# Other lags and orders in a software pipeline of five engines, and a variance combined on GpSimd

## The edit

`layer` takes one list of stages, and runs two steps more. All five lists get other lags and another order. VectorE's `add_mlp` is split, so that the statistics (`p_stats`) are a stage of their own. In attention items VectorE no longer aggregates the six statistics of a row into mean and variance; GpSimd combines the two halves (means of even and odd elements, and their sums of squares) into four times the variance, scaled by 4/C with 4 EPS, so that the root comes out halved; the factor 2 is folded into the weights `wqf`.

```diff
-        def layer(attn_stages, mlp_stages):
-            for step in range(ITEMS + 6):
-                for fn, lag, kinds in attn_stages + mlp_stages:
+        def layer(*stages):
+            for step in range(ITEMS + 8):
+                for fn, lag, kinds in stages:
                     k = step - lag
                     if 0 <= k < ITEMS and is_attn(k) in kinds:
                         fn(k, k % NG, k % 2)
...
             def z_rstd(k, n, u):
                 after(pool, "z_z", k - 2)
                 after(pool, "z_stats", k)
-                own(pool.tensor_scalar(ve[0][u][:], mv[0][u][:, :, 1], EPS, None, ALU.add))
+                if is_attn(k):
+                    mean_e, square_e, mean_o, square_o = (bn6[0][u][:, :, i] for i in (1, 2, 4, 5))
+                    own.do(pool.tensor_tensor(nm[0][u][:], mean_e, mean_o, ALU.subtract))
+                    own(pool.tensor_tensor(ve[0][u][:], square_e, square_o, ALU.add))
+                    own.do(pool.tensor_tensor(nm[0][u][:], nm[0][u][:], nm[0][u][:], ALU.mult))
+                    own(pool.tensor_scalar(ve[0][u][:], ve[0][u][:], 4.0 / C, 4.0 * EPS, ALU.mult, ALU.add))
+                    own(pool.tensor_tensor(ve[0][u][:], ve[0][u][:], nm[0][u][:], ALU.add))
+                else:
+                    own(pool.tensor_scalar(ve[0][u][:], mv[0][u][:, :, 1], EPS, None, ALU.add))
                 pool.tensor_tensor(rs[0][u][:], ve[0][u][:], mhalf[:], ALU.pow).then_inc(S("z_rstd"), 1)
...
-            layer([(z_rstd, 0, EACH)],
-                  [(stage_sums, 3, MLP), (lambda k, n, u: ln_rstd(pool, own, "p", 1, turn(k), n, u), 4, MLP)])
+            layer((lambda k, n, u: ln_rstd(pool, own, "p", 1, turn(k), n, u), 5, MLP), (z_rstd, 0, EACH),
+                  (stage_sums, 2, MLP))
...
-            own.do(dve.tensor_copy(wqf[:], bank[4][:, C:2 * C]))
+            own.do(tsc(wqf[:], bank[4][:, C:2 * C], 2.0, None, ALU.mult))
...
             def z_stats(k, n, u):
                 if is_attn(k) and k >= NG:
                     after(dve, "p_turned", turn(k) - NG)
-                ln_stats(dve, own, "z", 0, k, n, u, slots)
+                after(dve, "z_rstd", k - 2)
+                if not is_attn(k):
+                    return ln_stats(dve, own, "z", 0, k, n, u, slots)
+                for q in range(TPG):
+                    last = dve.bn_stats(bn6[0][u][:, q], one(slots, n * TPG + q))
+                last.then_inc(S("z_stats"), 1)
...
                 tt(group(slots, n), bank4(4 + u), tile4(3, u), ALU.add).then_inc(S("mlp_added"), 1)
+
+            def p_stats(k, n, u):
                 after(dve, "mlp_added", turn(k))
                 ln_stats(dve, own, "p", 1, turn(k), n, u, slots)
...
-            layer([(update, 4, ATTN)],
-                  [(affine, 5, MLP), (z_stats, 0, EACH), (attn, 3, ATTN), (add_mlp, 4, MLP), (attn_max, 2, ATTN)])
+            layer((p_stats, 5, MLP), (z_stats, 0, EACH), (affine, 6, MLP), (attn, 6, ATTN), (update, 7, ATTN),
+                  (add_mlp, 4, MLP), (attn_max, 4, ATTN))
...
-            layer([(attn_exp, 3, ATTN)],
-                  [(gelu, 3, MLP), (keep_z, 2, EACH), (z_scale, 1, EACH), (p_scale, 4, MLP)])
+            layer((gelu, 3, MLP), (keep_z, 2, EACH), (attn_exp, 4, ATTN), (z_scale, 0, EACH), (p_scale, 4, MLP))
...
-            layer([(attn_logits, 2, ATTN), (updates, 3, ATTN)],
-                  [(mlp, 3, MLP), (mlp_hidden, 2, MLP),
-                   (lambda k, n, u: ln_turn(pe, "z", k, n, u, ring[0][u], bank[u]), 1, EACH)])
+            layer((attn_logits, 3, ATTN), (mlp, 3, MLP), (mlp_hidden, 2, MLP),
+                  (lambda k, n, u: ln_turn(pe, "z", k, n, u, ring[0][u], bank[u]), 1, EACH), (updates, 5, ATTN))
```

## The program it belongs to

```python
x_in = _ln(x, lnkv_g, lnkv_b)
k = x_in @ wk + bk
v = x_in @ wv + bv
slots = q_mu + jnp.exp(q_logsig) * noise
for _ in range(T):                                  # T = 3
    prev = slots
    q = _ln(slots, lnq_g, lnq_b) @ wq + bq
    logits = jnp.einsum('bnd,bkd->bnk', k, q) / scale
    attn = jax.nn.softmax(logits, axis=-1) + EPS_ATTN
    attn = attn / jnp.sum(attn, axis=1, keepdims=True)
    upd = jnp.einsum('bnk,bnd->bkd', attn, v)
    slots = upd @ wu + bu + prev
    h = _ln(slots, lnm_g, lnm_b) @ w1 + b1
    slots = jax.nn.gelu(h, approximate=False) @ w2 + b2 + slots
    slots = _ln(slots + x_cls[:, None, :], lnp_g, lnp_b)
```

## Where the time went without the edit

| | |
|---|---|
| time, median of 3 | 1425.76 us (1424.78 to 1428.16) |
| profiled execution, own time | 1427.19 us |
| its span | 1425.4 us |
| PE busy | 1070.5 us (75%) |
| VectorE (DVE) busy | 815.4 us (57%) |
| ScalarE (ACT) busy | 558.1 us (39%) |
| GpSimd (POOL) busy | 557.2 us (39%) |
| mean granted TensorE clock | 0.684 |

### Its profile

One profiled execution on the slowest core, in us unless ns is written; L12 is line 12 of the kernel. 1 busy time (PEld: TensorE's weight loads), 2 busy tenths in 40 slices (PEclk: granted clock), 3 DMA queues, 4 the chain that ended last, 5 costly groups with the idle time before them and its releaser, 6 DMA issues. The chain is left out here.

```text
span 1425.4 us, 33606 instructions
## 1 busy us (share of the span) xinstructions
PE 1070.5 (75%) x10272; PEld 841.9 (59%) x10272; DVE 815.4 (57%) x3166; ACT 558.1 (39%) x1645; POOL 557.2 (39%) x1139
## 2 busy tenths in 40 slices
PE   2899999999999655865766447436524699999997
PEld 2777777777776553253544335324314588888886
DVE  7655555555555558386566457457545455555554
ACT  5433333333333344356654455446434322222221
POOL 3398777777775130018624433432435100000000
PEclk8755555555555565887756656656655699999999
DMA  4000000000000110030000000000000000000001
GB/s 155 1 0 0 0 0 0 0 0 0 0 0 0 45 37 22 1 148 1 0 2 1 1 1 1 1 0 2 1 0 1 1 1 0 0 0 0 0 0 59
DMA packets 2870, 17.12 MB, mean 12 GB/s; under 512 B 897, under 2 KB 1025, under 8 KB 1921
## 3 DMA queue, kind: packets, MB, share of 16 engines
q1 hardware_dynamic: 2816, 16.52, 3.0%
HBM read 14.42 MB, written 2.10 MB: 12 GB/s over the span
## 5 line engine op out<-in xcount | busy, mean ns | idle before, releaser
L1109 PE MATMUL bank<-zT_high_,weights_halves 128*128 x512 | 165.1, 404 | 11.0 <-ACTq L294 11.0
L903 ACT ACTIVATE ring<-bank 128x512 f32<-128x512 f32 x128 | 76.6, 599 | 220.5 <-PE bank L1109 220.5
L1552 PE MATMUL bank<-awb,W1B 128*128 128x4 f16 x4096 | 150.2, 167 | 0.5 <-DVE awb L1418 0.5
L1552 PEld LDWEIGHTS bank<-awb,W1B 128*128 128x128 f16 x4096 | 131.2, 105 | 24.5 <-issue 21.6
L735 DVE TENSOR_TENSOR ring<-ring,bank 128x512 f32<-128x512 f32 x128 | 88.1, 688 | 72.5 <-ACT ring L903 39.2
L1493 ACT ACTIVATE h<-bank,b_h 128x32 f32<-128x32 f32 x128 | 36.7, 287 | 233.4 <-PE bank L1567 233.4
L1102 PEld LDWEIGHTS bank<-W1B,ring 128*128 128x128 f32 x1024 | 122.9, 192 | 4.3
L1102 PE MATMUL bank<-W1B,ring 128*128 128x128 f32 x1024 | 123.3, 275 | 0.0
L409 PE MATMUL bank<-ident,ring 128*128 128x128 f32 x288 | 68.6, 384 | 55.4 <-ACT ring L400 39.4
L1109 PEld LDWEIGHTS bank<-zT_high_,weights_halves 128*128 128x128 f32 x512 | 93.1, 191 | 28.0 <-issue 11.1
L723 DVE SCALAR_TENSOR_TENSOR X<-bank,R,X 128x128 f32 x256 | 72.1, 345 | 62.1 <-PE bank L1102 62.1
(11 more groups left out here) (314 smaller groups left out, 2525.4 us busy)
## 6 DMA issues: line engine op xcount, KB each, us to landing
X<-x_dram SPq DMA_DIRECT2D x4, 512.0 KB, 5.7
R<-ctxT_dram SPq DMA_DIRECT2D x1, 2048.0 KB, 12.5
R<-ctx_tok_dram SPq DMA_DIRECT2D x1, 2048.0 KB, 8.1
R<-condb_dram SPq DMA_DIRECT2D x1, 2048.0 KB, 8.3
W1B<-wgu_dram SPq DMA_DIRECT2D x1, 2048.0 KB, 13.4
out_dram<-X SPq DMA_DIRECT2D x1, 2048.0 KB, 6.3
W1B<-wgf_dram SPq DMA_DIRECT2D x1, 1024.0 KB, 5.5
W1B<-wdn_dram SPq DMA_DIRECT2D x1, 1024.0 KB, 15.2
```

Source lines behind the costliest of these rows:

```text
L903: act.activation(ring[f][e % 2][:], bank[f][:], ACT.Silu).then_inc(S("ffn_silu"), 1)
L1109: last = mm(ps, wgu2[w_][:, e, at:at + P], zT2[z_][:, ds(n * 512, 512)], start=(i == 0), stop=(i == 2))
L1552: last = mm(psC[g][:, 4 * p:4 * p + 4], EWp[i][:, g * (BG // 2) + p, :], awb[g][:, 2 * p:2 * p + 2, :].rearrange("p b k -> p (b k)"), star ...
```

## Expected

After the change it took PE's work to bound attention items and the gelu, mlp, mlp_hidden ring MLP items: 24 x 4.4 + 24 x 5.0 = 226, plus 20, against 330 us; 84 us less, 1341 us, range 1320 to 1372.

## Measured

Change in run time: -8.4%.

| | before | after |
|---|---|---|
| time, median | 1426.48 us (4 runs) | 1306.75 us (4 runs; 1305.37 to 1307.81) |
| ratio | | 0.916, 95% interval 0.9144 to 0.9176 |
| profiled execution, own time | 1427.19 us | 1305.97 us |
| its span | 1425.4 us | 1304.3 us |
| VectorE busy | 815.4 us (57%) | 808.4 us (62%) |

The account below looks back on a forecast made before the run.

Parts of the forecast that it names:

- about 84 us: Whole kernel: gain from an old loop of 318 + 12 = 330 us becoming 246 us, nothing else changing length.
- The named ring: MLP items before, 9.12 us: closed chain gelu, mlp, add_mlp, p_stats, p_rstd, p_scale in one step, then the next gelu.
- ScalarE's wait of 5.26 us: MLP items before: between two p_scale groups 9.12 us apart, ScalarE had waited 5.26 us for GpSimd's nm.
- TensorE as the limit of attention items: Attention items after: longer lags remove the waits, PE's 4.2 us of work are the bound, 4.4 us instead of 5.76.
- a ring of gelu and the two products with some gaps: MLP items after: ring gelu, mlp, mlp_hidden, gelu and the engines' own work remain; 5.0 us per item with some gaps.
- 12 us for the tail: Old layer loop: 12 us for its tail added to 318 us, making 330 us.
- 226 us: New layer loop: 24 attention items at 4.4 us plus 24 MLP items at 5.0 us.
- 20 us for filling, draining and ScalarE's function tables: New layer loop: about 20 us for longer pipeline filling and draining and tables alternating where gelu and exp meet; 246 us total.
- The variance on GpSimd: Attention items: VectorE loses the aggregation, and GpSimd's additional small operations fit in its free time.

## Afterwards

### Why the kernel became faster, and where the prediction was wrong

The prediction was 1341 us with a range of 1320 to 1372 us; the kernel took 1306.75 us, less than the range allowed. The direction was right, and the gain was 119.7 us where about 84 us were forecast.

**The main cause.** VectorE works through its list in a fixed order, and in the kernel before two stages at the front of the list waited for other engines while the next item's work stood behind them. Affine waited for p_scale on ScalarE (4.6 us idle in most MLP items), and update waited for TensorE (1.36 us idle in most attention items). Moving affine behind add_mlp, with nothing else changed, took the kernel to 1361.7 us; moving update behind attn as well took it to 1333.3 us. The kernel before took 1427.5 us beside them, so the order of one engine's list alone gives 94 of the 120 us, with all lags, buffers and arithmetic as before. Putting affine back ahead of z_stats, at the lag that makes it wait for p_scale, cost 84.7 us in the kernel after.

In the trace with the two stages moved the items are shorter accordingly: MLP items 9.12 to 5.31 us, attention items 5.76 to 4.60 us. The Trainium skill, page "Perfetto Trace Analysis", section Optimization Strategy, says that a gap repeated through a stretch on the engine that should be saturated can mean that SBUF or PSUM has no room for the next tile, for which it names the buffer count. Here a repeated gap of 4.61 us went away with the same buffers, so in this kernel it was order.

**The named ring.** The prediction said that gelu waits on ScalarE behind p_scale and that the ring runs over gelu, the MLP's product and add_mlp. That step failed. Gelu does start right behind p_scale, but its product is ready long before it is wanted. With ScalarE's and TensorE's lists untouched the items fell to 5.31 us, and in the trace before every product had ended 1.5 to 9.9 us ahead of its add_mlp, in most MLP items some 9 us. The true ring is p_scale, affine, z_stats, add_mlp, statistics, p_rstd, and back to p_scale. The prediction had read the 9.12 us between two p_scale groups and ScalarE's wait of 5.26 us rightly, but had not followed which item each stage was at: the statistics that p_scale waited for came from an add whose product had been finished well ahead.

**What bounds an item afterwards.** The prediction had TensorE as the limit of attention items, 4.4 us, and for MLP items a ring of gelu and the two products with some gaps, 5.0 us. It named the wrong limit both times, with numbers not far off. Attention items take 4.30 us, with VectorE busy 18.75 of 20.30 us, whether TensorE's product for `update` takes 1.10 or 1.98 us. By their p_scale the MLP items of the first two iterations lie 4.6 to 6.0 us apart, 5.46 us in the mean. Two in each iteration take 5.9 us beside attention items, with GpSimd's instructions back to back; with the variance on VectorE these take 5.3 us. One takes 6.0 us either way, and there VectorE is busy 5.62 of 6.01 us. TensorE's granted clock rose from 0.62 to 0.79 over the loop, which is below full speed, and its busy time fell from 187.6 to 145.7 us for the same 1200 instructions. The clock is not what made the items shorter. The ring that bound the MLP items did not run over TensorE, and with the two stages moved the attention items lie 4.6 us apart whether the product takes 1.10 or 1.99 us. In the kernel before it did count in attention items: where the product took 1.10 us instead of 1.98 us, the item took 4.87 us instead of 5.76 us, still more than those 4.6 us. One iteration, from the root of its first attention item to that of the next iteration's, took 75.2 us (775.85 to 851.07 us), and the forecast of 8 x 4.4 + 8 x 5.0 = 75.2 us was equal to it by the cancelling of errors: MLP items above 5.0 us, and items at the seams of two kinds at 2.6 to 3.4 us.

**The sum.** The largest error in time was not in an item but in the size of the old loop. The prediction took the 318 us between the first and the last root and added 12 us for the tail, 330 us. Behind the last root the kernel before still had five p_scale groups to do, the last ones 7.2 us apart, so the tail was 36 us and the loop 356.0 us: 26 us too small. For the new loop it took 226 us plus 20 us for filling, draining and ScalarE's function tables, and 232.5 us were measured: 13.5 us too large. As three iterations of 75.2 us are the 226 us, the term that was mis-sized is the 20 us, of which about 7 were needed. The surplus gain in the loop is 39.5 us, and 2.4 us more outside it leave the 37 us that the two profiled executions show beyond the forecast (121.1 against 84 us). ScalarE's table loads did increase, from 5 to 11 in the loop at 1.28 us each, but ScalarE is not the bound there.

**The variance on GpSimd.** The prediction counted it as free, and as a help to VectorE, and took it for five more operations on GpSimd per attention item; it is four more, six instead of two. With the variance put back on VectorE the kernel after took 1297.6 us, 9.1 us less. In the two profiled executions 5.1 us of the difference lie in the loop: 2.3 us up to the second iteration's first root, 1.8 us in the second iteration and 0.9 us in the third. The other 3 us lie outside the loop, where the two kernels differ in one instruction on the weights; that part took 1068.5 to 1074.1 us in the profiled executions of the seven kernels, so its share stays open. From one iteration to the next the new lags put the statistics of attention items beside the last MLP items of the iteration before, where GpSimd is full, and two items there take 5.9 us with GpSimd's extra operations and 5.3 us without. Alone, in the kernel before, the same move made no difference (ratio 1.0004, 0.9987 to 1.0021), as 0.3 us gained in some attention items went against 0.5 us lost in some MLP items.

**What the longer lags bring.** The rest, from 1333.3 us with the two stages moved to 1297.6 us with all lags and orders of the change but not its variance, is 36 us. In the traces one iteration falls from 85.3 to 73.4 us. Between the roots of its first attention item and its first MLP item, the stretch in which the MLP items of the iteration before end, 47.1 us became 32.5 us; the following eight items took 38.2 and 40.9 us. So by its starts the gain lies at the seam from MLP to attention items, whose first stages now run while MLP items end. The other seam gains too, as the first iteration shows, which has no MLP items ahead of it and is 10.1 us shorter by the same roots (68.7 to 58.6 us). These are the last product for `update` and the first p_scale of the second iteration, with the two stages moved and then with all lags and orders of the change:

```profile
839.71 1.98 PE L1064 MATMUL bank<-R,ring 64*64 64x129 f32 x16 [2.31 <-DVEq L671]
...
850.46 1.65 ACT L873 ACTIVATE ring<-R,nm,rs 128x128 f32<-128x128 f32 x4 [1.98 <-POOL nm L387]
```

```profile
827.77 1.64 ACT L871 ACTIVATE ring<-R,nm,rs 128x128 f32<-128x128 f32 x4
...
830.15 1.10 PE L1061 MATMUL bank<-R,ring 64*64 64x129 f32 x16
```

The first MLP item reaches p_scale 10.7 us behind the last attention item's product in the one, and 2.4 us ahead of it in the other. That the lags cause this is read from the traces; no run changed them one by one, so the share of each stays open.

### What to carry to other kernels

Where engines work through fixed lists, look on each for the first stage that waits, and ask what stands behind it in the same list and who waits for that: a ring is closed by an engine's order as well as by data. Count in which step each end of a path stands before you call it a ring, as a path that spans two steps has two periods of the loop to be done in. Work moved to an engine that is idle on average costs time if the new schedule runs it in the stretch where that engine is full.

### What the runs showed of the hardware

Some operations of VectorE and GpSimd slow one another. In the kernel before, affine's multiply on VectorE (128x512) took 0.69 us in all 24 cases, and no GpSimd instruction ran beside it. With only affine moved behind add_mlp it took 1.37 to 1.40 us in 15 cases, where GpSimd's sum of two 128x512 tiles had begun 0.43 us earlier. GpSimd's operations on 128x4 took 0.24 and 0.23 us alone, and 0.56 and 0.64 us where they began beside VectorE's multiply and add. This adds 0.7 us to the 4.59 us that GpSimd's work took in the first such item, ahead of any affine, and makes the 5.31 us. Over the loop the same 216 instructions of GpSimd were busy 132.7 us in the kernel before and 147.0 us with both stages moved. Beside GpSimd's small operations add_mlp, which reads one of its inputs from PSUM, kept its 0.66 to 0.69 us. In the kernel after, VectorE's add took 0.86 us in the mean instead of 0.69 us:

```profile
L695 DVE TENSOR_TENSOR R<-ring,rows 128x512 f32<-128x512 f32 x24 | 20.6, 858 | 0.8
```

The Trainium skill, page "SBUF — State Buffer", section Who interferes with whom, says that a VectorE instruction with two SBUF inputs contends with a GpSimd instruction that reads SBUF, and that the ports they share are an exclusive lock. The traces agree for the sum of two tiles: VectorE's multiply or add that began behind it ended 0.55 us after it, whether it had begun 0.24 us behind it (1.68 us in all, in the kernel after) or 0.43 us behind it (1.38 us, with only affine moved), and the sum took 1.26 to 1.38 us. They do not show it for GpSimd's root on 128x4: in the kernel after, VectorE's multiply began 0.49 us into a root of 1.01 us and took 0.69 us.
